# The expert phase of a vision block in pairs of 64-row tiles

## The diff under test

The contraction of 192 is laid out as three chunks of 64 rows in both halves of the partitions: the upper half with the first 384 hidden columns, the lower with the other 384. `xn` holds each chunk twice, so that the transposes, now matmuls with an identity of 64 rows, write the same 64 x 128 block to both halves: the pair f takes tokens 64f to 64f+63. `up` does all three chunks as pairs. `down` does each 128-row block as a pair, of which each half adds into its own PSUM bank, and VectorE adds the two banks and `hb` in two steps. `down` no longer reads `w2_sb` at an address from a register: ScalarE copies the expert's second weights to `w2_now` for each tile.

```diff
-        w1a_sb = sb("w1a_sb", [128, NE, HID])
-        w1b_sb = sb("w1b_sb", [128, NE, HID // 2])
+        w1_sb = sb("w1_sb", [128, NE, 3, HID // 2])
...
                     low, high = w1[:, :, 0, :], w1[:, :, 1, :]
-                    sp.dma_start(w1a_sb[0:KC], low).then_inc(w1_loaded, 16)
-                    sp.dma_start(w1a_sb[KC:128], high[0:128 - KC]).then_inc(w1_loaded, 16)
                     for f in range(2):
-                        sp.dma_start(w1b_sb[64 * f:64 * f + 64],
-                                     high[128 - KC:KC, :, f * HID // 2:(f + 1) * HID // 2]).then_inc(w1_loaded, 16)
+                        cols, p = slice(f * HID // 2, (f + 1) * HID // 2), 64 * f
+                        sp.dma_start(w1_sb[p:p + 64, :, 0, :], low[0:64, :, cols]).then_inc(w1_loaded, 16)
+                        sp.dma_start(w1_sb[p:p + 32, :, 1, :], low[64:KC, :, cols]).then_inc(w1_loaded, 16)
+                        sp.dma_start(w1_sb[p + 32:p + 64, :, 1, :], high[0:32, :, cols]).then_inc(w1_loaded, 16)
+                        sp.dma_start(w1_sb[p:p + 64, :, 2, :], high[32:KC, :, cols]).then_inc(w1_loaded, 16)
                     for r, row in enumerate((b1[0], low[0], low[64], high[128 - KC])):
...
-                        half, some = slice(f * HID // 2, (f + 1) * HID // 2), slice(64 * f, 64 * f + 64)
-                        dve.tensor_tensor(w1a_sb[:, e, half], w1a_sb[:, e, half], s_bank[f][:, 0:HID // 2], ALU.add)
-                        dve.tensor_tensor(w1b_sb[some, e, :], w1b_sb[some, e, :], s_bank[f][some, 0:HID // 2],
+                        some = slice(64 * f, 64 * f + 64)
+                        dve.tensor_tensor(w1_sb[some, e, :, :], w1_sb[some, e, :, :],
+                                          s_bank[f][some, 0:HID // 2].unsqueeze(1).to_broadcast([64, 3, HID // 2]),
                                           ALU.add).then_inc(shift_added, 1)
...
-        xn = s2("xn", [128, 2, E + 64])
+        xn = s2("xn", [128, 2, 2 * E])
         hb = s2("hb", [128, 4, E])
-        xnT = s2("xnT", [128, 2, 2, FT])
-        w1a_now = s2("w1a_now", [128, 2, HID])
-        w1b_now = s2("w1b_now", [128, 2, HID // 2])
+        xnT = s2("xnT", [128, 2, 3, FT])
+        w1_now = s2("w1_now", [128, 2, 3, HID // 2])
+        w2_now = s2("w2_now", [128, 2, PJ, E])
         hT = s2("hT", [128, 2, PJ, FT])
         y = s2("y", [128, 2, E])
         h_bank = [whole.enter_context(nc.psum_tensor(f"h_bank{n}", [128, 2, 512], F32)) for n in range(2)]
-        x_bank = whole.enter_context(nc.psum_tensor("x_bank", [128, 512], F32))
-        y_bank = whole.enter_context(nc.psum_tensor("y_bank", [128, 512], F32))
+        x_bank = whole.enter_context(nc.psum_tensor("x_bank", [128, 2, 512], F32))
+        y_bank = whole.enter_context(nc.psum_tensor("y_bank", [128, 2, 512], F32))
...
+        HALVES = (slice(0, 64), slice(64, 128))
...
             def tr_x(t, par):
                 pe.wait_ge(xn_made, t + 1)
                 wait(pe, xT_read, t)
-                pe.transpose(x_bank[:, 0:FT], xn[:, par, 0:128], ident[:, :])
-                pe.transpose(x_bank[:, FT:2 * FT], xn[:, par, 128:256], ident[:, :]).then_inc(xT_written, 1)
+                for c in range(3):
+                    for f, some in enumerate(HALVES):
+                        mm = pe.matmul(x_bank[:, f, c * 64:c * 64 + 64], xn[some, par, c * 128:c * 128 + 128],
+                                       ident[some, some], start=True, stop=True,
+                                       tile_position=(64 * f, 0))
+                mm.then_inc(xT_written, 1)
 
             def up(t, par):
                 pe.wait_ge(xT_read, t + 1)
                 pe.wait_ge(w1_copied, t + 1)
                 wait(pe, gelu_made, t - 1)
-                for j in range(PJ):
-                    f, k = j // 3, j % 3
-                    pe.matmul(h_bank[par][:, f, k * FT:(k + 1) * FT], w1a_now[:, par, j * 128:(j + 1) * 128],
-                              xnT[:, par, 0, :], start=(k == 0), stop=False)
                 for k in range(3):
-                    for f in range(2):
-                        some = slice(64 * f, 64 * f + 64)
-                        mm = pe.matmul(h_bank[par][:, f, k * FT:(k + 1) * FT], w1b_now[some, par, k * 128:(k + 1) * 128],
-                                       xnT[some, par, 1, :], start=False, stop=(k == 2), tile_position=(64 * f, 0))
+                    for c in range(3):
+                        for f, some in enumerate(HALVES):
+                            mm = pe.matmul(h_bank[par][:, f, k * FT:(k + 1) * FT],
+                                           w1_now[some, par, c, k * 128:(k + 1) * 128], xnT[some, par, c, :],
+                                           start=(c == 0), stop=(c == 2), tile_position=(64 * f, 0))
                 mm.then_inc(h_written, 1)
 
-            def down(t, par, e):
+            def down(t, par):
                 pe.wait_ge(gelu_made, t + 1)
+                pe.wait_ge(w2_copied, t + 1)
                 wait(pe, y_made, t)
                 for j in range(PJ):
-                    mm = pe.matmul(y_bank[:, 0:E], hT[:, par, j, :],
-                                   w2_sb[:, bass.ds(e, 1), j, :].rearrange("p e n -> p (e n)"),
-                                   start=(j == 0), stop=(j == PJ - 1))
+                    for f, some in enumerate(HALVES):
+                        mm = pe.matmul(y_bank[:, f, 0:E], hT[some, par, j, :], w2_now[some, par, j, :],
+                                       start=(j == 0), stop=(j == PJ - 1), tile_position=(64 * f, 0))
                 mm.then_inc(y_written, 1)
 
             tr_x(0, 0)
 
             def run(t, slot, q):
                 par = slot % 2
-                if has_former(t):
-                    former = expert(t - 1)
                 up(t, par)
                 if has_next(t):
                     tr_x(t + 1, 1 - par)
                 if has_former(t):
-                    down(t - 1, 1 - par, former)
+                    down(t - 1, 1 - par)
 
             all_tiles(pe, run)
-            down(NFT - 1, (NFT - 1) % 2, expert(NFT - 1))
...
-                act.activation(xnT[:, par, :, :], x_bank[:, 0:2 * FT].rearrange("p (c t) -> p c t", c=2),
+                act.activation(xnT[:, par, :, :].rearrange("p c (f t) -> p f c t", f=2),
+                               x_bank[:, :, 0:3 * 64].rearrange("p f (c t) -> p f c t", c=3),
                                ACT.Identity, bias=one_at[:, 0:1]).then_inc(xT_read, 1)
...
+                copy_w2(t, par)
+
+            def copy_w2(t, par):
+                e = act.value_load(at(tile_expert, t), min_val=0, max_val=NE - 1)
+                wait(act, y_written, t - 1)
+                settle(act)
+                act.activation(w2_now[:, par, :, :].rearrange("p j n -> p (j n)"),
+                               w2_sb[:, bass.ds(e, 1), :, :].rearrange("p e j n -> p (e j n)"),
+                               ACT.Copy).then_inc(w2_copied, 1)
...
                 dve.wait_ge(gathered[par], (k + 1) * 16)
 
                 wait(dve, xT_written, t - 1)
-                for to, some in ((slice(0, E), slice(0, E)), (slice(E, E + 64), slice(128, E))):
-                    ins = dve.tensor_scalar(xn[:, par, to], got[:, par, some], got[:, par, E:E + 1],
-                                            got[:, par, E + 1:E + 2], ALU.subtract, ALU.mult)
-                ins.then_inc(xn_made, 1)
+                dve.tensor_scalar(xn[:, par, :].rearrange("p (c a n) -> p c a n", c=3, a=2),
+                                  got[:, par, 0:E].rearrange("p (c n) -> p c n", c=3).unsqueeze(2).to_broadcast(
+                                      [128, 3, 2, 64]), got[:, par, E:E + 1], got[:, par, E + 1:E + 2],
+                                  ALU.subtract, ALU.mult).then_inc(xn_made, 1)
...
                 wait(dve, h_written, t - 1)
                 settle(dve)
-                dve.tensor_copy(w1a_now[:, par, :], w1a_sb[:, bass.ds(e, 1), :].rearrange("p e n -> p (e n)"))
-                dve.tensor_copy(w1b_now[:, par, :],
-                                w1b_sb[:, bass.ds(e, 1), :].rearrange("p e n -> p (e n)")).then_inc(w1_copied, 1)
+                dve.tensor_copy(w1_now[:, par, :, :].rearrange("p c n -> p (c n)"),
+                                w1_sb[:, bass.ds(e, 1), :, :].rearrange("p e c n -> p (e c n)")).then_inc(w1_copied, 1)
...
-                dve.tensor_tensor(y[:, slot % 2, :], y_bank[:, 0:E], hb[:, slot, :], ALU.add).then_inc(y_made, 1)
+                dve.tensor_tensor(y[:, slot % 2, :], y_bank[:, 0, 0:E], hb[:, slot, :], ALU.add).then_inc(y_half, 1)
+                dve.wait_ge(y_half, t + 1)
+                settle(dve)
+                dve.tensor_tensor(y[:, slot % 2, :], y_bank[:, 1, 0:E], y[:, slot % 2, :], ALU.add).then_inc(y_made, 1)
```

More of the change, by code:

```diff
@@ L758, in shift_w1 @@
                 def shift_w1():
-                    pe.wait_ge(w1_loaded, 16 * 8)
+                    pe.wait_ge(w1_loaded, 16 * 12)
```

(10 more changed lines are left out.)

## The computation

```python
h = patches(x) @ W.T + b
h = h + attention(layernorm(h))          # 12 heads of 16, partial RoPE
x = layernorm(h)                         # E = 192
top = argmax(x @ Wg + bg)                # one of 4 experts for each token
g = gelu(x @ W1[top] + b1[top])          # 192 -> 768, exact gelu
out = h + g @ W2[top] + b2[top]          # 768 -> 192
```

## Where the time went without the edit

| what | before |
|---|---|
| time, median of 3 runs (lowest to highest) | 1941.94 us (1940.18 to 1948.16) |
| the profiled execution, its time and its span | 1944.3 us, 1941.8 us |
| busy, whole span: TensorE, VectorE, ScalarE, GpSimd | 89%, 63%, 43%, 50% |
| busy from 1600 to 1700 us (expert phase): the same four | 100.00, 49.28, 26.19, 55.59 us |
| granted TensorE clock from 1600 to 1700 us | 1.00 |
| gelu, 128 x 768, one | 811 ns |
| `xnT` <- `x_bank`, 128 x 256, one | 468 ns |
| `w1a_now` and `w1b_now` copies, one of each | 574 and 395 ns |
| VectorE's `y` <- `y_bank` + `hb`, one | 355 ns |
| first gather to last scatter | 1457.92 us to 1931.46 us and its landing |

### Its profile

One profiled execution on the slowest core, in us unless ns is written; L12 is line 12 of the kernel. 1 busy time (PEld: TensorE's weight loads), 2 busy tenths in 40 slices (PEclk: granted clock), 3 DMA queues, 4 the chain that ended last, 5 costly groups with the idle time before them and its releaser, 6 DMA issues. The chain is left out here.

```text
span 1941.8 us, 50714 instructions
## 1 busy us (share of the span) xinstructions
PE 1726.4 (89%) x14292; PEld 1406.8 (72%) x14293; DVE 1220.2 (63%) x3850; ACT 835.6 (43%) x1918; POOL 973.9 (50%) x1555
## 2 busy tenths in 40 slices
PE   5779999899899989989989998999838999999997
PEld 4557676676667767666767766676618999999996
DVE  2337777768676777767767776777754444444542
ACT  1245555555555555545554555555502222222221
POOL 5334555454554545555454555545114555555553
PEclk9789999999999999999999999999858999999999
DMA  4453434344443444444343444434201111111111
GB/s 131 102 130 99 116 92 112 98 100 119 86 112 92 105 100 105 117 95 106 96 111 85 108 118 88 114 70 111 59 21 36 45 43 43 43 41 43 44 43 29
DMA packets 170211, 165.53 MB, mean 85 GB/s; under 512 B 122246, under 2 KB 139122, under 8 KB 169850
## 3 DMA queue, kind: packets, MB, share of 16 engines
q1 hardware_dynamic: 153466, 142.33, 29.8%
q0 software_dynamic: 13440, 19.84, 3.6%
q10 hardware_dynamic: 3072, 0.61, 0.2%
HBM read 113.53 MB, written 48.92 MB: 84 GB/s over the span
## 5 line engine op out<-in xcount | busy, mean ns | idle before, releaser
L1007 DVE TENSOR_REDUCE nmax<-s_bank 98x2 f32<-98x392 f32 x768 | 418.4, 562 | 330.3 <-PE s_bank L667 320.6
L869 ACT ACTIVATE prob<-st_bank 98x392 f32<-98x392 f32 x768 | 373.9, 494 | 286.0 <-PE st_bank L685 278.6
L667 PE MATMUL s_bank<-kst,qst 96*98 96x196 bf16 x1536 | 274.9, 262 | 60.1 <-DVE nmax L1007 53.6
L667 PEld LDWEIGHTS s_bank<-kst,qst 96*98 96x98 bf16 x1536 | 162.6, 127 | 170.7 <-DVE nmax L1007 108.6
L685 PE MATMUL st_bank<-qst,kst 98*98 98x196 bf16 x1536 | 264.9, 255 | 14.5 <-ACT prob L869 8.3
L1148 POOL TENSOR_TENSOR qkT<-qkT,part 96x448 f32<-96x448 f32 x112 | 115.7, 1033 | 232.6 <-ACT part L778 232.3
L1430 ACT ACTIVATE hT<-h_bank 128x768 f32<-128x768 f32 x102 | 82.7, 811 | 342.5 <-PE h_bank L1388 335.8
L1396 PE MATMUL y_bank<-x_sb,hT 128*128 x1224 | 216.0, 326 | 0.6 <-DVE y L1501 0.6
L588 PE MATMUL work<-wqk_sb,hnT 96*112 96x384 f32 x448 | 176.4, 517 | 41.7 <-ACT hnT L778 41.5
L1396 PEld LDWEIGHTS y_bank<-x_sb,hT 128*128 128x128 f32 x1224 | 196.5, 190 | 1.1 <-issue 0.9
L685 PEld LDWEIGHTS st_bank<-qst,kst 98*98 98x98 bf16 x1536 | 159.6, 127 | 42.5 <-issue 21.0
(11 more groups left out here) (128 smaller groups left out, 3026.6 us busy)
## 6 DMA issues: line engine op xcount, KB each, us to landing
x_sb<-xT_dram SPq DMA_DIRECT2D x112, 336.0 KB, 3.4
parts<-part SPq DMA_DIRECT2D x384, 73.5 KB, 3.1
qst<-parts SPq DMA_DIRECT2D x384, 73.5 KB, 2.3
kst<-parts SPq DMA_DIRECT2D x384, 73.5 KB, 2.3
token_rows<-h SPq DMA_DIRECT2D x16, 594.1 KB, 4.7
x_sb<-w_dram SPq DMA_DIRECT2D x1, 2304.0 KB, 10.8
qst<-nT ACTq DMA_DIRECT2D x128, 4.6 KB
expert_lists<-tok_now,place_i POOLq DMA_INDIRECT x112
```

What stands on the lines that cost most here:

```text
L667: mm = pe.matmul(s_bank[hd % S_BANKS][0:QC, k * TOK:(k + 1) * TOK], qst[0:SK, f, s, k * QC:(k + 1) * QC], kst[0:SK, f, s, :], start=True, ...
L869: act.activation(prob[:, prob_of(i, slot), :, :], st_bank[slot % 2][0:QC, 0:2 * TOK].rearrange("p (k t) -> p k t", k=2), ACT.Exp, scale=fl ...
L1007: dve.tensor_reduce(nmax[:, :, stack_of(hd)], s_bank[hd % S_BANKS][0:QC, 0:2 * TOK].rearrange("p (k t) -> p k t", k=2), AX.X, ALU.max, neg ...
```

## A guess before measuring

TensorE was taken to bound the kernel, at 4.37 us a tile instead of 4.53, with GpSimd's 4.30 as second floor: 1941.9 - 100 x 0.16 + 1.5 = about 1927 us, range 1914 to 1945.

## Measured

Slower: a run takes 0.65% more time than it did.

| what | before | after |
|---|---|---|
| median (lowest to highest), 8 runs each | 1942.36 us (1938.46 to 1948.16) | 1960.40 us (1950.19 to 1963.49) |
| ratio after to before, 95% interval | | 1.0065, 1.0043 to 1.0088 |
| the profiled execution, its time and its span | 1944.3 us, 1941.8 us | 1952.29 us, 1950.5 us |
| first transpose of the expert phase to the end of the span | 1461.5 to 1941.8: 480.3 us | 1460.0 to 1950.5: 490.5 us |
| TensorE a tile, start to start of the transposes | 4.53 us | 4.63 us |

The changed kernel is slower, by 0.65% by the ratio with its interval, which is 12.6 us (8.4 to 17.1); the two medians lie further apart, by 18.0 us. The profiled executions differ by less than either, 8.7 us of span: the expert phase is 10.2 us longer, and the first phase happened to end 1.5 us earlier.

What follows compares the result with a forecast made beforehand.

Steps and rivals of the forecast that it cites:

- What changes between full and half height cost: TensorE, each tile: two changes between full and half rows cost 0.20 and 0.15 us; the 0.35 us go with all in pairs.
- What a pair of the products costs: Both products on TensorE: a pair costs what one full-height instruction does, 0.112 us, so the first product's 18 pairs take 2.01.
- The rival price of 0.145 a pair: Any pair costs 0.145 us: first product 2.61, second product and transposes grow, kernel near 1990 us; slower was given 0.11.
- the size of the transposes: Six pairs on TensorE: 0.056 us each if stream-bound, 0.112 if load-bound, so 0.34 to 0.67 against 0.37 before.
- The range of the period: TensorE's time a tile after the change: 4.30 to 4.63 us, taken as 4.37, or 0.16 less than before.
- kept the second product at 1.95 us: TensorE's second product, as 12 pairs, still takes 1.95 us a tile.
- the adds of the last two tiles: End of the kernel: the adds are exposed in the last two tiles and give back about 1.5 us.
- ScalarE's copy of w2 stays off the path: The copy, about 1.1 us, lifts ScalarE from 1.2 to about 2.4 us a tile, without setting the pace.
- The second floor: GpSimd's two index copies, the waits before its indirect transfers and the transfers themselves sum to 4.30 us a tile.

## Afterwards

### Why the prediction was wrong

I had predicted 1927 us, 1914 to 1945, and faster. The kernel takes 1960.4 us against 1942.4, ratio 1.0065 (1.0043 to 1.0088). A pair below is two instructions, one on each 64-row half of the array; a float32 `matmul` shows as two instructions, its two passes.

**The main cause.** The transposes became six matmuls of two passes, that is six pairs, and these take 0.62 us a tile where two one-pass transposes took 0.37. The second product's piece behind them grew by 0.06, to 2.01. Together that is 0.31 us lost a tile against 0.20 won in the first product, and the trace's expert phase is 10.2 us longer. With one-pass transposes in pairs the transposes took 0.18 us and the first tiles 4.19 to 4.20 each, before GpSimd held the rest at 4.65. With one index copy of GpSimd's left out too (all tiles behind the first two are then scattered to the rows of those two), a tile took 4.19 us and the kernel 1912.4 us, ratio 0.9850 (0.9817 to 0.9883). The copy of w2, the two buffers and the second add were all still in it.

**What changes between full and half height cost: right.** I had read 0.35 us a tile from the chain before. Full-height transposes put between the products in pairs brought back 0.35 us: they and the second product took 2.63 us where their own work makes 2.28. The Trainium skill says of this, page "TensorEngine Tiling (Array Packing)", section "Key Properties", that a change of tiling mode drains the engine. The traces show its price, 0.35 us for two changes, and not the drain itself.

**What a pair of the products costs: right.** I had said 0.112 us a pair, 2.01 for the first product; 2.01 was measured. The rival price of 0.145 a pair did not come true.

**The step that failed: the size of the transposes.** The forecast gave them 0.34 to 0.67 us, according to whether the stream or the weight loads bound them, and then took about 0.41, near the stream's end. They took 0.62, near the loads' end. Streaming 128 columns instead of 64 through them left a tile at 4.63 us, so the stream is not what they pay for; the loads or the issue are, and no run tells these two apart. The range of the period, 4.30 to 4.63, just held the 4.63; choosing 4.37 in it had no row behind it. Nor did the forecast's range follow its own period: by its sum 4.63 makes 1941.9 + 10 + 1.5 = about 1953 us, and the range stopped at 1945. A record that bore on it was there in the trace before: two-pass weight loads of 187 to 192 ns, against about 140 for the transposes' own.

**The second product and the ends.** The forecast kept the second product at 1.95 us; its piece is 2.01 behind the short transposes and 1.95 behind the longer ones. It charged 1.5 us for the adds of the last two tiles; the traces show 0.9, which is 0.4 in TensorE's wait for the last sum but one and 0.5 from the last second product to the last scatter. That ScalarE's copy of w2 stays off the path was right: it takes 1.16 us (I had estimated 1.1), and TensorE is busy all the time from 1500 to 1900 us.

**The second floor: seen, and put too low.** I had summed GpSimd to 4.30 us a tile from the shortest of each row. With half of the second product left out, the kernel before ran at 4.43 us a tile, held by GpSimd. In the changed kernel, with the transposes made one-pass and nothing else, a tile still took 4.65 us on average and the kernel 1961.2. So even cheap transposes would not have made this change pay: GpSimd held it to 4.65 us a tile, and the kernel before took 4.53. TensorE's 4.63 and that 4.65 lie within 0.02 us of each other, which is why mending the transposes alone showed nothing. So the forecast had this floor wrong too: its 4.37 us a tile lies below both 4.43 and 4.65.

**What stays open.** The expert phase explains 10 to 14 us. The two comparisons of the same kernels gave 1.0065 and 1.0102, 12.6 and 19.8 us. The rest lies ahead of the expert phase, where two traces of the changed kernel differ by 9.5 us among themselves. The same spread is there without the change: the kernel before started its first transpose at 1461.5 us in one trace, and at 1469.9 with half of the second product left out, which touches nothing ahead of it. The six traces with the changed loading of w1 start it at 1458.5 to 1469.5 us. Whether the change lengthens the first phase a little is not settled. Why a pair of two-pass matmuls takes 0.104 us where a pair of one-pass transposes takes 0.06 is not settled either; only the longer weight loads, 188 ns against 138, point at a reason. That VectorE's single longer copy stretches GpSimd's copies is seen where they coincide, 0.59 us against 0.20; it was not tested by an edit of its own. The relief of GpSimd was tried only with one-pass transposes.

### What to carry to other kernels

Where two engines need nearly the same time a tile, sum both, with means and not with the shortest rows, before you price a gain on one: here TensorE's 4.63 and GpSimd's 4.65 us hid each other. The gain on TensorE alone gave nothing, and with GpSimd relieved too the ratio was 0.985. A matmul with an identity is not a transpose at half the columns: in float32 it showed as two passes, each with a weight load of 188 ns against a transpose's 138, and halving its moving columns saved 0.008 us of 0.112 a pair. Price it from a row of a two-pass matmul with the same weights, and not by its columns. Where a forecast term has two bounds a factor of two apart and the whole gain lies between them, say so in the chances, or take the dearer one.

### What the runs showed of the hardware that was not expected

- A pair of 64-row passes of float32 matmuls with 128-column loads took 0.104 us with 64 moving columns and 0.112 with 128, and a pair of one-pass transposes with 64 took 0.06 us.
- GpSimd's copy of 128 x 1 indices took 0.20 us alone and 0.59 when it fell into VectorE's copy of 128 x 1152, which went from 0.76 to 0.99.
- Two executions of one kernel began the expert phase at 1460.0 and 1469.5 us. TensorE's clock, at 0.50 in the pause ahead of it, was at 0.70 in the first 10 us of work and at 1.00 behind them in one, and still at 0.50 and then at 0.96 in the other.
